# Second attention of a two-layer block: q, k, v projected once per 128-token chunk, turns written out and reordered, spans at odd offsets scored as two products of 32

### Which function is being tuned?

```python
# x: (4, 1024, 256), 16 heads of 16 channels, WIN = 64, step = 32
qkv = (x @ W_qkv + b_qkv).reshape(B, L, 3, 16, 16).transpose(2, 0, 3, 1, 4)
win_idx = arange(31)[:, None] * 32 + arange(64)[None, :]
qw, kw, vw = (a[:, :, win_idx, :].transpose(0, 1, 2, 4, 3) for a in qkv)
attn = softmax(einsum('bhndw,bhnew->bhnde', qw, kw) * 16 ** -0.5)
o = einsum('bhnde,bhnew->bhndw', attn, vw)       # 31 windows of 64 tokens
o = o.reshape(B, 16, -1, 16).transpose(0, 2, 1, 3).reshape(B, -1, 256)[:, :1024]
o = o @ W_out + b_out      # then: x = x + gate_a * o; h = modulated layer norm of x
                           # x = x + gate_b * (shared expert(h) + 2 of 16 experts(h))
```

### Which lines change?

q and k of a chunk of 128 tokens are projected once and kept (four chunks and 32 tokens more, five projections of qk and of v in all), and so are the values. The windows read slices of what is kept. A window that starts at an odd multiple of 32 is scored as two products over 32 tokens that add up in PSUM. The output bias becomes a matmul with rows of ones. GpSimd's loop over turns goes, and all engines' turns are written out: GpSimd first adds and gathers all of layer 0's rows and then only takes powers for the norms. The residual is stored without layer 1's normalized rows, which the shared expert's stage adds in (one more VectorE operation per unit there). Some tiles share memory with others. The first normalization moves from VectorE to ScalarE, and the second one is folded into the modulation.

```diff
+def chunk_of(c):
+    return (WIN * c + WT - 1) // P
+class Turn:
+    def __init__(self, c):
+        self.scores = c if c < NC else None
+        self.values = c - 1 if 0 <= c - 1 < NC else None
+        self.route = c - 2 if 0 <= c - 2 < NC else None
+        self.top = c - 3 if 0 <= c - 3 < NC else None
+        self.prepare = (c + 3) // 2 if c % 2 and (c + 3) // 2 < HC else None
+        self.project = (c + 2) // 2 if c % 2 == 0 and (c + 2) // 2 < HC else None
...
-            ffn_add(2)
-            gather(4)
...
-            def route(c):
-                norm_pool(pool, lnf, fp, k["mhalf"], fv, FV(c, "eps"))
-                pool.wait_ge(fv, FV(c, "h"))
-                reach(pool, stored, 16 * c)
-                if isinstance(c, int) and c == 0:
-                    pool.wait_ge(gb_in, 16)
-                pool.tensor_tensor(xp[:], h[:], k["gbrow"][:], ALU.mult).then_inc(fp, 1)
-                apart(pool, fp, FP(c, "gate"), seen_p)
-                pool.tensor_tensor(xp[:], xp[:], x[:, :, c, 0:D], ALU.add).then_inc(fp, 1)
...
+            for c in range(2, NC):
+                ffn_add(c)
+                if c + 2 < NC:
+                    gather(c + 2)
+            for tn in turns:
+                if tn.route is not None:
+                    norm_pool(pool, lnf, fp, k["mhalf"], fv, FV(tn.route, "eps"))
+                if tn.prepare is not None:
+                    norm(tn.prepare)
...
+            def low(j):
+                m = B * width(j)
+                v.wait_ge(na, NA(j, "hi"))
+                v.tensor_tensor(hS[:, 1, :, 0:m], hT[:, :, 0:m], hS[:, 0, :, 0:m].bitcast(F32), ALU.subtract).then_inc(n_lo, 1)
+            def biased(j):
+                v.wait_ge(n_qk, j + 1)
+                if j == 0:
+                    v.wait_ge(loads2, 16 * 7)
+                if j < LAST:
+                    v.tensor_tensor(qk[:, B * j:B * (j + 1)], X[:], w["bqk"][:].unsqueeze(1).to_broadcast([P, B, 2 * D]), ALU.add).then_inc(n_bias, 1)
+                else:
+                    v.tensor_tensor(qk[:, B * j], X[:, 0], w["bqk"][:], ALU.add).then_inc(n_bias, 1)
...
+            def stats_h(c):
+                stats(lnf, fv, FV, c, [(ov, OV(c, "x")), (fv, FV(c - 1, "h"))])
+            def h_of(c):
+                norm_newton(v, lnf, fv, FV, c, fp, FP(c, "pow"))
+                if c == 0:
                     v.wait_ge(shift_in, 16 * 2)
-                v.tensor_tensor(h[:], xnf[:], w["cb"][:], ALU.mult).then_inc(fv, 1)
-                v.wait_ge(fv, FV(c, "scale"))
-                v.tensor_tensor(h[:], h[:], w["sb"][:], ALU.add).then_inc(fv, 1)
-            def logits(c):
-                v.wait_ge(ft, FT_(c, "logits"))
-                reach(v, fv, FV(c - 1, "kept"))
-                v.tensor_tensor(lg[:], Y[:, 2, 0:B * E1].rearrange("p (b e) -> p b e", b=B),
-                                w["rb"][:].unsqueeze(1).to_broadcast([P, B, E1]), ALU.add).then_inc(fv, 1)
+                    v.wait_ge(wv, WV(0, "wog"))
+                for b in range(B):
+                    ins = v.scalar_tensor_tensor(out=hm1[:, b], in0=x[:, b, c, 0:D], scalar=lnf.mv[:, b, 0:1], in1=w["cb"][:, b], op0=ALU.subtract, op1=ALU.mult)
+                ins.then_inc(fv, 1)
+                v.wait_ge(fv, FV(c, "scaled"))
+                v.wait_ge(stored, 16 * (c + 1))
+                for b in range(B):
+                    ins = v.scalar_tensor_tensor(out=x[:, b, c, 0:D], in0=hm1[:, b], scalar=lnf.y[:, b:b + 1], in1=w["sb"][:, b], op0=ALU.mult, op1=ALU.add)
+                ins.then_inc(fv, 1)
...
+            for tn in turns:
+                if tn.top is not None:
+                    largest(tn.top)
+                if tn.route is not None:
+                    stats_h(tn.route)
+                if tn.prepare is not None:
+                    stats_a(tn.prepare)
+                if tn.route is not None:
+                    h_of(tn.route)
+                if tn.prepare is not None:
+                    newton_a(tn.prepare)
+                if tn.scores is not None:
+                    less_max(tn.scores)
+                if tn.values is not None:
+                    turned(tn.values)
+                if tn.project is not None:
+                    biased(tn.project)
+                if tn.scores is not None:
+                    softmax(tn.scores)
+                if tn.prepare is not None:
+                    low(tn.prepare)
+                if tn.values is not None:
+                    add(tn.values)
...
+            def project_v(j):
+                m = B * width(j)
+                pe.wait_ge(n_bias, j + 1)
                 for g in range(T2):
                     for t_ in range(T2):
                         cols = slice(2 * D + g * P, 2 * D + (g + 1) * P)
-                        ins = product3(pe, X[:, g], w["qkvh"][:, t_, cols], w["qkvl"][:, t_, cols],
-                                       win[:, 0, t_], win[:, 1, t_], t_ == 0, t_ == T2 - 1)
-                ins.then_inc(st, 1)
+                        ins = product3(pe, X[:, g, 0:m], w["qkvh"][:, t_, cols], w["qkvl"][:, t_, cols],
+                                       hS[:, 0, t_, 0:m], hS[:, 1, t_, 0:m], t_ == 0, t_ == T2 - 1)
+                ins.then_inc(n_v, 1)
+            def rows_of(n, b):
+                c, first = n // B, STEP * (n % B)
+                if c < LAST:
+                    return B * c + b, first
+                return B * LAST, STEP * b
+            def score(c, b, g, wi, part, start, stop):
+                i, rows = part
+                r = 2 * (b % 2) + g
+                return pe.matmul(X[:, 2 * wi + b // 2, r * P:(r + 1) * P], qk[rows, i, g * P:(g + 1) * P],
+                                 qk[rows, i, D + g * P:D + (g + 1) * P], start=start, stop=stop)
+            def quarter(n, b):
+                i, first = rows_of(n, b)
+                return i, slice(first, first + STEP)
+            def scores(c):
+                n = 2 * c + 1
+                pe.wait_ge(n_bias, chunk_of(c) + 1)
+                for m in range(4):
+                    g, pair = m % 2, (m // 2, m // 2 + 2)
+                    order = (n, n + 1) if m % 2 == 0 else (n + 1, n)
+                    for b in pair:
+                        ins = score(c, b, g, 1, quarter(order[0], b), True, False)
+                    ins.then_inc(halved, 1)
+                    for b in pair:
+                        i, first = rows_of(2 * c, b)
+                        score(c, b, g, 0, (i, slice(first, first + WIN)), True, True)
+                    pe.wait_ge(halved, 4 * c + m + 1)
+                    for b in pair:
+                        ins = score(c, b, g, 1, quarter(order[1], b), False, True)
+                ins.then_inc(scored, 1)
...
+                    pe.matmul(Y2[:, b * D:(b + 1) * D], w["one2"][:], w["bog2"][:, b, :], start=True, stop=False)
                     for g in range(T2):
-                        ins = pe.matmul(Y2[:, b * D:(b + 1) * D], z[:, b, g, :], w["wog"][:, b, g, :], start=g == 0, stop=g == T2 - 1)
...
+            turn_x(0)
+            turn_x(1)
+            pe.wait_ge(na, NA(0, "h"))
+            project_qk(0)
+            project_v(0)
+            pe.wait_ge(n_vT, 1)
+            for tn in turns:
+                if tn.scores is not None:
+                    c = tn.scores
+                    if c and turns[c - 1].project is not None:
+                        pe.wait_ge(n_vT, turns[c - 1].project + 1)
+                    if c and turns[c - 1].prepare is not None:
+                        pe.wait_ge(na, NA(turns[c - 1].prepare, "h"))
+                    reach(pe, pairs_out, c)
                     scores(c)
-                if d:
-                    turn_in(c - 2, b)
-                if a:
-                    values(c)
-                if b:
-                    out(c - 1)
-                if d:
-                    logits(c - 2)
-            pipeline(pe, turn)
+                if tn.values is not None:
+                    weigh(tn.values)
+                if tn.project is not None:
+                    pe.wait_ge(pairs_out, tn.scores + 1)
+                    project_qk(tn.project)
+                if tn.route is not None:
+                    turn_h(tn.route, tn.values)
+                if tn.prepare is not None:
+                    pe.wait_ge(pairs_out, tn.scores + 1)
+                    turn_x(tn.prepare)
+                if tn.values is not None:
+                    out(tn.values)
+                if tn.project is not None:
+                    project_v(tn.project)
+                if tn.route is not None:
+                    logits(tn.route)
...
+                v.tensor_tensor(o, o, tiles[:, bass.ds(4 * un.u, 4), 0:D], ALU.add).then_inc(mixed, 1)
+                v.wait_ge(mixed, MX(un.u, "added"))
...
```

(269 more changed lines are left out.)

196 lines of the change are left out of this document (84 added, 112 removed).

### What does the profiler show before the change?

The page is one execution under the profiler, slowest core; times in us unless marked ns, Lnnn a source line. Parts: engine busy times, 40 slices in busy tenths (PEclk is TensorE's granted clock), DMA queues, the critical chain, the costliest instruction groups (busy, mean ns, idle before and its releaser), DMA issues. The chain is left out here.

```text
span 1382.1 us, 20824 instructions
## 1 busy us (share of the span) xinstructions
PE 1186.4 (86%) x7112; PEld 1043.5 (76%) x7112; DVE 819.0 (59%) x1712; ACT 547.2 (40%) x1010; POOL 542.6 (39%) x396
## 2 busy tenths in 40 slices
PE   4789999999999999991567888855999799999995
PEld 2568888888888888870456676744888799999995
DVE  2545666655345555554577888865655566666662
ACT  3335465453321221111243435323443455555552
POOL 1322233222110000005674223311567378888886
PEclk9679999999999999995688899966999899999998
DMA  8110010100009971105111000005454657666662
GB/s 291 54 62 32 31 47 16 46 16 28 19 28 133 172 124 40 39 24 164 31 35 47 16 15 15 31 16 170 157 170 152 171 145 168 164 158 168 147 119 39
DMA packets 111249, 120.94 MB, mean 88 GB/s; under 512 B 12713, under 2 KB 102029, under 8 KB 111048
## 3 DMA queue, kind: packets, MB, share of 16 engines
q1 hardware_dynamic: 67944, 74.90, 17.6%
q0 software_dynamic: 21552, 33.91, 11.0%
q10 hardware_dynamic: 21680, 11.16, 5.9%
HBM read 73.22 MB, written 46.58 MB: 87 GB/s over the span
## 5 line engine op out<-in xcount | busy, mean ns | idle before, releaser
L2284 POOL DMA_INDIRECT out<-expert_out,ew_idx x80 | 139.9, 1749 | 34.3 <-issue 20.7
L1356 POOL DMA_INDIRECT gathered<-ffn_out,slots x32 | 36.3, 1133 | 236.7 <-POOLq L272 225.3
L264 PE MATMUL X<-expert_hin,ew_h 128*128 128x320 f32 (+1 forms) x384 | 120.8, 315 | 2.4 <-DVE expert_hin L1890 1.7
L265 PE MATMUL X<-expert_hin,ew_h 128*128 128x320 f32 (+1 forms) x384 | 119.8, 312 | 0.0
L266 PE MATMUL X<-expert_hin,ew_l 128*128 128x320 f32 (+1 forms) x384 | 119.6, 312 | 0.0
L2293 POOL DMA_INDIRECT ew_gains<-batch_gates,ew_batch x80 | 91.4, 1143 | 43.5 <-issue 23.2
L842 DVE TENSOR_TENSOR f_parts<-f_hid,f_parts 128x512 fp32r<-128x512 f32 x64 | 54.7, 855 | 89.8 <-ACT f_parts L612 89.7
L692 ACT ACTIVATE f_parts<-X 128x512 fp32r<-128x512 f32 x66 | 35.8, 595 | 178.3 <-PE X L1191 178.3
L1183 PE MATMUL Y<-rw,f_hS 128*128 (+1 forms) x396 | 100.5, 402 | 0.0
L1201 PE MATMUL X<-rw,f_parts 128*128 (+1 forms) x264 | 93.9, 394 | 1.5 <-DVE f_parts L950 1.5
L496 POOL DMA_INDIRECT ffn_rows<-b_h,slots x32 | 32.0, 1000 | 152.6 <-DVE slots L831 145.3
(11 more groups left out here) (385 smaller groups left out, 3493.4 us busy)
## 6 DMA issues: line engine op xcount, KB each, us to landing
expert_rows<-a_mem ACTq DMA_DIRECT2D x1, 10320.0 KB, 84.2
ew_rows<-expert_rows SPq DMA_DIRECT2D x16, 645.0 KB, 4.6
ew_raw<-in_L_ffn_w_gate SPq DMA_DIRECT2D x16, 352.0 KB, 5.2
ew_raw<-in_L_ffn_w_up SPq DMA_DIRECT2D x16, 352.0 KB, 5.9
a_xn<-ffn_rows SPq DMA_DIRECT2D x33, 128.0 KB, 2.2
ffn_out<-f_hid SPq DMA_DIRECT2D x33, 128.0 KB, 1.7
staging<-in_L_ffn_w SPq DMA_DIRECT2D x8, 512.0 KB, 3.8
x_residual<-c_x SPq DMA_DIRECT2D x8, 512.0 KB, 2.9
```

What stands on the lines that cost most here:

```text
L264: pe.matmul(out, wh, xh, start=start, stop=False)
L265: pe.matmul(out, wh, xl, start=False, stop=False)
L2284: pool.indirect_dma_start(dram["out"], bass.IndirectOffsetOnAxis(idx[:, un.q, j:j + 1], 0), sw.out[:, un.q, j, :], None, compute_op=ALU.ad ...
```

### How fast was the old version?

| | before |
|---|---|
| median of 3 runs | 1379.76 us (1377.7 to 1380.88) |
| profiled execution | 1383.84 us, span 1382.1 us |
| TensorE matmul, whole span | busy 1186.4 us, 86% |
| TensorE weight load, whole span | busy 1043.5 us, 76% |
| VectorE, whole span | busy 819.0 us, 59% |
| ScalarE, whole span | busy 547.2 us, 40% |
| GpSimd, whole span | busy 542.6 us, 39% |
| first and last addition of the q, k bias | at 669.9 and 883.2 us |

### What was predicted before the run?

It took a ring of VectorE and TensorE, each busy about 25 us, to bound a 30 us turn. Seven turns saving about 6.5 us each give 45 us, less 3 and 2 leaves 40: from 1379.8 to 1340 us (1319 to 1360).

### Did it help?

The changed kernel takes 1435.13 us, the median of 4 runs (1430.14 to 1441.98), against 1380.32 us before, also the median of four; the ratio is 1.04 (95% interval 1.035 to 1.045). It is slower by 55 us. The profiled execution has a span of 1428.4 us, 46.3 us longer than before.

What follows compares the result with a forecast made beforehand.

Steps and rivals of the forecast that it cites:

- TensorE ... adds 2 us for scores in halves and the bias: TensorE's list per turn: sheds about 5 us of projections, adds 2 us for split scores and the output bias matmul.
- VectorE's savings: VectorE's work per turn: most q, k bias (some 1 us), about 1 us window parts, 1 us norm, some 3 us softmax.
- the first two softmax steps: VectorE steps of 2.3 and 1.8 us beside GpSimd; without its three large operations some 3 us a turn come back.
- the ring: VectorE and TensorE waiting on each other bound a 30 us turn, each busy about 25 us; the change cuts this.
- GpSimd's stall: Second turn's norm waits for GpSimd's power behind all six additions: near 710 us, wanted at about 690, 20 us lost.
- The split between turns: Turn length estimated at 22 us without a projection and 26 us with one, 24 us on average.
- The added operation in the shared stage: One more VectorE addition per unit in the shared expert's stage, costing 1 or 2 us if it shows.
- The strongest other way: Waits between score halves and late logits restore the 30 us turn while GpSimd's delay stays: 1390 us; slower had chance 0.04.

### Why was the prediction wrong?

It forecast 1340 us (1319 to 1360) and gave faster a chance of 0.94; measured were 1435 us. The main cause is that the odd windows are scored as two products over 32 tokens: that alone costs 59 us in the old kernel and 62 us in the new one.

- **The step that failed: "TensorE ... adds 2 us for scores in halves and the bias".** Scoring the odd windows as two products over 32 tokens makes the scores of a turn about 10.3 us long instead of 2.2. With the old form of the scores in the changed kernel the time is 1373 us, 62 us less; with nothing but the split scores in the old kernel it is 1441 us, 59 us more. The prediction names no row for its 2 us. They fit the old price, 2.16 us for 32 instructions (0.07 us each), by which the 16 more that the 24 products need are 1.1 us. That price held only because the old products went to the upper and the lower half of the rows in turn: 16 products on one half took 3.8 us at full clock (0.12 us each, as much as the weighing's 128-row instructions, 3.68 us for 32). The Trainium skill ("TensorE: Matmul & The Clock Gate", The mechanism) says that a weight load overlaps running matmuls only on other row groups; the trace of the 16 products agrees, with 0.07 against 0.12 us. The rows are not the whole of it: 24 products that change halves each time still took 4.3 us at full clock, and the kernel 1394 us. Then the clock fell to its lower level in the middle of the scores and doubled what was left.
- **The clock was left out of the sum.** In the stage's turns it was granted at 0.64 to 0.78 instead of 0.87. The weighing behind the scores went from 3.7 to 7.1 us at half clock, and with the old scores it was 3.8 us again. TensorE was marked busy when the clock fell, so a busy row is no promise of clock.
- **The bias matmul was mis-sized too.** At full clock the output projection with it takes 5.4 us a turn (796.36 less 790.96), where the 16 instructions without it took 3.45 us before (757.23 less 753.78): the bias alone is the 2 us that were to pay for both. At half clock the projection takes 9.9 us (962.37 less 952.46); the rows below show bias instructions of 0.58 us, with weight loads that idle for 0.22 and 0.65 us around them. The Trainium skill ("TensorEngine Tiling (Array Packing)", Key Properties) states that changing the tiling mode drains TensorE; gaps around a 33-row product between 128-row ones agree with it. No run leaves the bias out, so its share of the total stays open.
- **VectorE's savings were right in size and came off the path.** It was busy 16 to 18 us of 30 instead of 25, and the first two softmax steps fell from 2.3 and 1.8 us to 0.35 and 0.48 us with GpSimd no longer beside them. (In the kernel before, at 894 us, with GpSimd idle, they also took 0.34 and 0.48 us.) But the ring that is left, the loop of waits that sets a turn's length, is a serial chain through TensorE. With the old scores in the changed kernel the five turns behind GpSimd's stall took 26.0 us on average, not 24. The split between turns was the wrong way round: those with a whole chunk's projection took 24.7 us, where 26 were forecast, and those without one 26.6 to 26.8 us, where 22 were.
- **The drain was put at nothing.** From the last turn's scores to the shared expert's first product of activations the kernel before took 69 us, and the changed kernel with the old scores 86 us. That is the largest part of what is missing when the scores are cheap: with them the kernel gained 9 us and not 40. Of the 17 us more, 11 are the last two output projections, 9.9 us each with the bias at half clock against 3.6 and 4.9 us before. That is read from the traces; no run separates it.
- **GpSimd's stall was right, and hidden by the slow scores.** The power came at 706 us where about 710 was forecast, but VectorE waited 8 us for it, not 20, since the turn before it was already slow. With the old form of the scores it waited 22.3 us, until 705.5 us.
- **The added operation in the shared stage was 1 or 2 us "if it shows".** It shows: without it the kernel took 1425 us, 10 us less, and that stage 108.5 instead of 117.3 us. It is 1.2 us, seven times, in VectorE's queue ahead of the product that TensorE waits for.
- **The strongest other way had the right engine and the wrong reason.** It had the waits between halves and late logits bring the ring back to 30 us and the time to 1390 us. The ring was 33.6 us, and without the waits the time was the same, 1435 us.

TensorE's timeline in the changed kernel, at half clock, of a whole output projection:

```profile
952.46 0.58 PE L1739 MATMUL Y<-bog_parts,one_rows 33*128 33x256 f32 x1 [2.41 <-DVE b_z L1562]
952.96 2.07 PE L1741 MATMUL Y<-wog,b_z 128*128 128x256 f32 x4
954.97 0.29 PEld L1739 LDWEIGHTS Y<-bog_parts,one_rows 33*128 33x128 f32 x1 [0.65 <-issue]
954.97 0.58 PE L1739 MATMUL Y<-bog_parts,one_rows 33*128 33x256 f32 x1
955.48 1.35 PEld L1741 LDWEIGHTS Y<-wog,b_z 128*128 128x128 f32 x4 [0.22 <-issue]
955.48 2.07 PE L1741 MATMUL Y<-wog,b_z 128*128 128x256 f32 x4
...
960.50 2.07 PE L1741 MATMUL Y<-wog,b_z 128*128 128x256 f32 x4
962.37 3.43 PE L1757 MATMUL Y<-rw,c_hT 128*128 128x16 f32 x16
```

and at full clock (1.00 in 790.9 to 796.3 us), up to the logits that follow it:

```profile
790.96 0.38 PE L1739 MATMUL Y<-bog_parts,one_rows 33*128 33x256 f32 x1 [0.31 <-DVE b_z L1562]
791.27 1.13 PE L1741 MATMUL Y<-wog,b_z 128*128 128x256 f32 x4
...
796.36 1.85 PE L1757 MATMUL Y<-rw,c_hT 128*128 128x16 f32 x16
```

and the same in the kernel before, also at full clock (1.00 in 753.8 to 757.2 us):

```profile
753.78 3.62 PE L1715 MATMUL Y<-wog,b_z 128*128 128x256 f32 x16
757.23 1.85 PE L1729 MATMUL Y<-rw,c_hT 128*128 128x16 f32 x16
```

### What carries over to other kernels?

Before a short product is split, look at how its neighbours lie on the rows: a row of TensorE that is cheap because two halves of the array take turns is no price for products on one half. Splitting 16 products a turn into 24 was the price of saving nearly half of the projections here, and the kernel lost 55 us by it; with the split alone it lost 59 us. Where a change makes TensorE's queue the ring, price its new parts at the lower clock as the bad case (the weighing took 7.1 us there and 3.7 at the upper one), and count an operation on another engine at its full length wherever TensorE waits for that queue.

### What did the runs show that was not expected?

- The granted clock fell while TensorE was marked busy without a gap: 1.00 in 868 to 872 us, 0.53 in the next 4 us, within the same row of 32-row products. With the old 64-row products in the changed kernel it stayed at 1.00 from 770 to 800 us, in other stretches it was lower there too (0.66 from 750 to 770 us), and its mean from 690 to 850 us was 0.79.
- Overlap is worth more the more products there are: alternating halves were worth 6 us with 16 products a turn and 41 us with 24.
- Semaphore waits between dependent halves, four a turn, cost nothing that the times show: 1435.45 us without, 1435.13 us with them.
- The place of the products explains the split scores only in part. In the kernel before, the split products change halves eight times in a turn, about as often as the old ones, and still take 12.4 us. Why is open.
